# A gated recurrent layer on eight cores: inputs 2 and 3 loaded ahead of Wq, q of three tiles by halves of Wq, three fp32 transposes a pair, the last gates a step later

**Profile.** The page is one execution under the profiler, slowest core; times in us unless marked ns, Lnnn a source line. Parts: engine busy times, 40 slices in busy tenths (PEclk is TensorE's granted clock), DMA queues, the critical chain, the costliest instruction groups (busy, mean ns, idle before and its releaser), DMA issues.

```text
span 546.5 us, 10813 instructions; the slowest of 8 cores (544.3 to 546.5 us)
## 1 busy us (share of the span) xinstructions
PE 509.3 (93%) x2824; PEld 235.4 (43%) x2824; DVE 374.6 (69%) x739; ACT 382.9 (70%) x769; POOL 174.2 (32%) x169
## 2 busy tenths in 40 slices
PE   1569899999999999999999999999999999799996
PEld 1134444444444444444444444444444444334442
DVE  3547758676868686868787877878687557565534
ACT  2242644567888887888888888888888777969521
POOL 8200002132214133333333333424243233634322
PEclk9999999999999999999999999999999999989999
DMA  8999928832446555554556453645333332453332
GB/s 145 236 246 203 174 81 227 161 116 79 127 145 156 155 155 155 132 165 130 154 136 160 91 183 115 158 129 165 108 117 116 116 118 78 155 187 122 124 147 77
DMA packets 25571, 78.50 MB, mean 144 GB/s; under 512 B 7076, under 2 KB 7204, under 8 KB 24744
## 3 DMA queue, kind: packets, MB, share of 16 engines
q1 hardware_dynamic: 22344, 63.13, 39.2%
q0 software_dynamic: 3168, 14.68, 13.7%
HBM read 70.33 MB, written 16.91 MB: 160 GB/s over the span
## 4 chain that ended last, share of the span: by engine, by line
PE 83%; DVE 5%; issue 4%; ACT 4%; DMA 3%; POOL 0%; DVEq 0%; ACTq 0%; POOLq 0%
PE bank L370 26%; PE bank L474 20%; PE bank L491 19%; PE bank L451 4%; PE bank L523 3%; DMA xb<-x 3%; PE bank L496 2%; PE bank L362 2%; PE bank L511 2%; ACT xnt_h L640 1%; PE bank L431 1%; PE bank L533 1%; DVE st L791 1%; DVE st L792 1%; ACT pzb L721 1%
## 5 line engine op out<-in xcount | busy, mean ns | idle before, releaser
L302 POOL TENSOR_TENSOR area<-area 128x1024 f32<-128x1024 f32 x31 | 73.2, 2360 | 260.8 <-DVE area L878 260.8
L491 PE MATMUL bank<-wb_h,xnt_h 128*128 128x512 bf16 x512 | 120.9, 379 | 0.0
L474 PE MATMUL bank<-wvo_h,xnt_h 128*128 128x512 bf16 x512 | 117.9, 383 | 0.9 <-DVE ncsf L907 0.7
L721 ACT ACTIVATE pzb<-pzb,bkc 128x128 f32<-128x128 f32 x256 | 109.8, 517 | 0.0
L474 PEld LDWEIGHTS bank<-wvo_h,xnt_h 128*128 128x128 bf16 x512 | 49.7, 99 | 58.3 <-issue 6.3
L370 PE MATMUL bank<-wq_h,xnt_h 128*128 128x512 bf16 x256 | 64.1, 395 | 11.1 <-ACT xnt_h L640 9.5
L491 PEld LDWEIGHTS bank<-wb_h,xnt_h 128*128 128x128 bf16 x512 | 48.4, 97 | 55.3
L327 POOL TENSOR_SCALAR_AFFINE_SELECT pzb<-pzb 128x1024 f32<-128x1024 f32 x32 | 63.6, 1988 | 19.6 <-DMA pzb<-pzs 19.6
L1002 DVE TENSOR_TENSOR area<-bank,bbc 128x512 f32<-128x512 f32 x64 | 43.4, 681 | 36.0 <-PE bank L496 35.5
L370 PE MATMUL bank<-wk_h,xnt_h 128*128 128x512 bf16 x256 | 60.1, 379 | 1.4 <-DVE q_sb L813 1.1
L370 PE MATMUL bank<-wal_h,xnt_h 128*128 128x512 bf16 x256 | 60.6, 380 | 0.0
(11 more groups left out here) (128 smaller groups left out, 663.1 us busy)
## 6 DMA issues: line engine op xcount, KB each, us to landing
pzb<-pzs SPq DMA_DIRECT2D x32, 512.0 KB, 5.4
area<-x SPq DMA_DIRECT2D x32, 512.0 KB, 3.4
out<-area SPq DMA_DIRECT2D x31, 512.0 KB, 5.9
xb<-x SPq DMA_DIRECT2D x22, 512.0 KB, 5.8
xb<-x POOLq DMA_DIRECT2D x4, 512.0 KB, 24.5
wv_h<-wv POOLq DMA_DIRECT2D x2, 1024.0 KB, 31.5
wo_h<-wo POOLq DMA_DIRECT2D x2, 1024.0 KB, 26.7
wb_h<-wb POOLq DMA_DIRECT2D x2, 1024.0 KB, 15.2
```

Source lines behind the costliest of these rows:

```text
L302: e.tensor_tensor(xr(j), xr(j), tb(j), op=ALU.add).then_inc(s_o, 1)
L474: ins = e.matmul(bank[4 + hf][:], xnt(j, kk), wvo_h[:, co:co + 512], start=(kk == 0), stop=(kk == KCH - 1))
L491: e.matmul(bank[6 + hf][:], xnt(j, kk), wb_h[:, co:co + 512], start=(kk == 0), stop=False)
L721: e.activation(out=t[:, :, h:h + 1], in_=t[:, :, h:h + 1], func=AF.Exp, bias=bkc[:, b + h:b + h + 1]).then_inc(s_wex, 1)
```

**Old kernel.**

- time, median of 3 runs: 547.34 us (547.22 to 547.62)
- profiled execution, its own time: 548.09 us
- its span, slowest of 8 cores: 546.5 us (cores 544.3 to 546.5)
- TensorE matmuls busy: 509.3 us, 93% of the span
- ScalarE busy: 382.9 us, 70%
- VectorE busy: 374.6 us, 69%
- GpSimd busy: 174.2 us, 32%
- TensorE's share of the chain that ended last: 83%

**Reference program.**

```python
# branch 1: per sequence, log-space recurrence over tokens, 8 heads
q = (xn @ W_q.T).reshape(B, S, 8, 64);  k = (xn @ W_k.T).reshape(B, S, 8, 64)
v = xn @ W_v.T
b = (q * k).sum(-1) * SCALE
a = -softplus(xn @ W_alpha_w.T + W_alpha_b).reshape(B, S, 8, 64).sum(-1)
ln_t = logaddexp(a_t + ln_{t-1}, b_t)             # per head
state_t = exp(a_t) * state_{t-1} + exp(b_t) * v_t # kept as log and sign
y_t = (state_t * exp(-ln_t)).sum(heads);  s = y @ W_o.T
# branch 2: base product and 8 routed low-rank products
logits = xn @ router_w.T + router_b;  gating = softmax(logits)
f = xn @ base_w.T + base_b + 2 * einsum(xn @ lora_A, lora_B, gating)
out = x + s * silu(f)
```

**Modification.** Loads: GpSimd issues the loads of tiles 2 and 3 ahead of those of Wq. Head: TensorE transposes tiles 0, 1 and 2, does the first four of eight matmuls of q for these three tiles into three PSUM banks, transposes tile 3, does the second four of the three, and then goes on with q(3), the transpose of tile 4, q(4), and so on; VectorE and ScalarE follow that order. Pairs: the sums of b and a lie in one tile, `ab2`, at different partitions, so one fp32 transpose replaces two; `exp` of `decays` is written to partitions 64 to 103 of `bmp` instead of a tile of its own, so `back` does two fp32 transposes instead of three; VectorE's copy `absb` is split in two. Gates: those of the last two pairs are transposed and copied one step later. The diff, cut:

```diff
--- before.py
+++ after.py
@@ -148,7 +148,9 @@
         def q_bank(i):
-            return bank[4] if i < HEAD and i % 2 == 1 else bank[6]
+            if i < HEAD:
+                return bank[(6, 4, 5, 6, 4, 6)[i]]
+            return bank[6]
         def k_bank(i):
             return bank[5] if i < HEAD and i % 2 == 1 else bank[7]
@@ -240,7 +242,7 @@
             return t if t is not None and t < NS else None
         def xT_tile(i):
-            t = {1: 8, 2: 9, 9: 10}.get(i) if i < L else i + 1
+            t = {1: 8, 3: 9, 9: 10}.get(i) if i < L else i + 1
             return t if t is not None and t < NS else None
@@ -258,6 +260,8 @@
                 e.dma_start(xbuf(i), dx[s, r, :]).then_inc(s_xhead[i], 16)
             e.memset(sg[:], 1.0).then_inc(s_const, 1)
+            load_x(2)
+            load_x(3)
             load_w("wq", dwq, wq_h, 0)
             load_w("wq", dwq, wq_h, 1)
             e.memset(idf[:], 0.0).then_inc(s_const, 1)
@@ -267,19 +271,17 @@
             e.wait_ge(s_const, 3)
             e.tensor_copy(idh[:], idf[:]).then_inc(s_const, 1)
             e.memset(rbx[:], 0.0).then_inc(s_const, 1)
-            for i in range(2, HEAD):
+            for i in range(4, HEAD):
                 load_x(i)
             load_w("wk", dwk, wk_h, 0)
             load_w("wk", dwk, wk_h, 1)
             e.memset(ones_h[:], 1.0).then_inc(s_const, 1)
-            e.memset(av2[:], 0.0).then_inc(s_const, 1)
-            e.memset(bq2[:], 0.0).then_inc(s_const, 1)
+            e.memset(ab2[:], 0.0).then_inc(s_const, 1)
             for i in range(HEAD, L):
                 load_x(i)
             load_w("wal", dwal, wal_h, 0)
             load_w("wal", dwal, wal_h, 1)
             e.memset(bmp[:], 0.0).then_inc(s_const, 1)
-            e.memset(eet[:], 0.0).then_inc(s_const, 1)
             e.memset(pz[:], 0.0).then_inc(s_const, 1)
             e.memset(eer[:], 0.0).then_inc(s_const, 1)
             e.memset(epr[:], 0.0).then_inc(s_const, 1)
@@ -363,22 +365,30 @@
                                       xn_h[:, (i % 2) * D + k * 128:(i % 2) * D + (k + 1) * 128], idh[:])
                 ins.then_inc(s_xT, 1)
-            def proj(dst, i, w_h, name, first=True):
-                for k in range(KCH):
+            def proj(dst, i, w_h, name, first=True, ks=range(KCH)):
+                for k in ks:
                     if i == 0 and k % 4 == 0:
                         wait_w(e, name, k // 4)
                     ins = e.matmul(dst[:], xnt(i, k), w_h[:, k * 512:(k + 1) * 512],
                                    start=(first and k == 0), stop=(k == KCH - 1))
                 return ins
-            def q(i):
+            def q(i, half=None):
+                if half is not None:
+                    if half == 0:
+                        e.wait_ge(s_xnt, i + 1)
+                    ins = proj(q_bank(i), i, wq_h, "wq", ks=range(4 * half, 4 * half + 4))
+                    if half == 1:
+                        ins.then_inc(s_q, 1)
+                    return
                 e.wait_ge(s_xnt, i + 1)
                 if i == HEAD:
                     e.wait_ge(s_lg, HEAD - 2)
                 if i == L:
                     e.wait_ge(s_voa, KCH)
                 elif 2 <= i < L:
-                    e.wait_ge(s_qsb, i - 1 if i < HEAD else i)
+                    e.wait_ge(s_qsb, (i - 2 if i < 5 else 4) if i < HEAD else i)
                 if i - L >= 1:
                     e.wait_ge(s_tb, 2 * (i - L) - 1)
                 proj(q_bank(i), i, wq_h, "wq").then_inc(s_q, 1)
@@ -386,6 +396,9 @@
             def k(i):
                 if i == HEAD:
                     e.wait_ge(s_lg, HEAD)
+                if i == 1:
+                    e.wait_ge(s_qsb, 3)
                 if i == L:
                     e.wait_ge(s_vod, KCH)
                 elif 2 <= i < L:
@@ -541,22 +554,20 @@
                 else:
                     e.wait_ge(s_bkc, p)
                 e.wait_ge(s_bq, 2 * p + 2)
+                e.wait_ge(s_av, 2 * p + 2)
                 bo = (p % RB) * 128
-                e.transpose(bank[2][:, 128:256], bq2[:, bo:bo + 128], idf[:])
-                e.wait_ge(s_av, 2 * p + 2)
-                e.transpose(bank[2][:, 0:128], av2[:, bo:bo + 128], idf[:]).then_inc(s_abT, 1)
+                e.transpose(bank[2][:, 256:384], ab2[:, bo:bo + 128], idf[:]).then_inc(s_abT, 1)
             def back(p):
-                e.wait_ge(s_ab, p + 1)
+                e.wait_ge(s_ab, 2 * p + 2)
                 if p > 0:
                     e.wait_ge(s_g, p)
                 e.wait_ge(s_bmp, p + 1)
+                e.wait_ge(s_ee, p + 1)
                 e.transpose(bank[2][:, 0:128], bmp[:], idf[:])
-                e.wait_ge(s_ee, p + 1)
-                e.transpose(bank[2][:, 128:256], eet[:], idf[:])
                 e.wait_ge(s_pz, p + 1)
-                e.transpose(bank[2][:, 256:384], pz[:], idf[:]).then_inc(s_bk, 1)
+                e.transpose(bank[2][:, 128:256], pz[:], idf[:]).then_inc(s_bk, 1)
             def gates(p):
                 e.wait_ge(s_bkc, p + 1)
@@ -565,22 +576,32 @@
                 e.transpose(gTh[:, 128:256], gx_h[:, 128:256], idh[:]).then_inc(s_gT, 1)
             xT(0)
-            for i in range(HEAD):
-                if i == 0:
-                    xT(1)
-                q(i)
-                if 0 < i < HEAD - 1:
-                    xT(i + 1)
+            xT(1)
+            xT(2)
+            for i in range(3):
+                q(i, 0)
+            xT(3)
+            for i in range(3):
+                q(i, 1)
+            q(3)
+            xT(4)
+            q(4)
+            xT(5)
+            q(5)
             for i in range(HEAD):
                 k(i)
                 if i in (3, 5):
                     xT(HEAD + i // 2 - 1)
             def chains(c):
-                if c % 2 == 0 and 0 <= c // 2 - 2 < NP:
+                if c % 2 == 0 and 0 <= c // 2 - 2 < NP - 2:
                     gates(c // 2 - 2)
                 if c % 2 == 0 and 0 <= c // 2 - 1 < NP:
                     ab_rows(c // 2 - 1)
+                if c % 2 == 1 and NP - 2 <= (c - 5) // 2 < NP:
+                    gates((c - 5) // 2)
                 if c % 2 == 1 and 0 <= c // 2 - 1 < NP:
                     back(c // 2 - 1)
@@ -684,7 +705,7 @@
                     e.wait_ge(s_bk, p)
                 else:
                     e.wait_ge(s_const, NCONST)
-                e.activation(out=eet[0:40, :], in_=bmp[0:40, :], func=AF.Exp,
+                e.activation(out=bmp[64:104, :], in_=bmp[0:40, :], func=AF.Exp,
                              bias=pt[:, 127:128]).then_inc(s_ee, 1)
                 e.wait_ge(s_zt, p + 1)
                 if p > 0:
@@ -735,12 +756,19 @@
             xnt_out(0)
             ln_rstd(2)
             xnt_out(1)
-            for i in range(HEAD):
-                q_out(i)
-                if 2 <= i + 1 < HEAD:
-                    xnt_out(i + 1)
-                if i + 3 < HEAD:
-                    ln_rstd(i + 3)
+            ln_rstd(3)
+            xnt_out(2)
+            xnt_out(3)
+            q_out(0)
+            ln_rstd(4)
+            q_out(1)
+            q_out(2)
+            ln_rstd(5)
+            xnt_out(4)
+            q_out(3)
+            xnt_out(5)
+            q_out(4)
+            q_out(5)
             e.wait_ge(s_rmd, 16)
             e.activation(out=rm_h[:], in_=srm, func=AF.Copy).then_inc(s_rmh, 1)
             ln_rstd(6)
@@ -816,11 +844,11 @@
                 p, s = i // 2, i % 2
                 e.wait_ge(s_prod, i + 1)
                 if i == 0:
-                    e.wait_ge(s_const, 8)
+                    e.wait_ge(s_const, 7)
                 if p >= RB:
                     e.wait_ge(s_abT, p - RB + 1)
-                bo = (p % RB) * 128 + 32 * s
-                e.tensor_reduce(bq2[:, bo:bo + 8].unsqueeze(2),
+                bo = (p % RB) * 128 + 64 + 32 * s
+                e.tensor_reduce(ab2[:, bo:bo + 8].unsqueeze(2),
                                 qs(i).rearrange("p (h w) -> p h w", h=H),
                                 axis=AX.X, op=ALU.add).then_inc(s_bq, 1)
@@ -837,7 +865,7 @@
                 if p >= RB:
                     e.wait_ge(s_abT, p - RB + 1)
                 bo = (p % RB) * 128 + 32 * s
-                e.tensor_reduce(av2[:, bo:bo + 8].unsqueeze(2),
+                e.tensor_reduce(ab2[:, bo:bo + 8].unsqueeze(2),
                                 al(i)[:].rearrange("p (h w) -> p h w", h=H),
                                 axis=AX.X, op=ALU.add, negate=True).then_inc(s_av, 1)
@@ -885,7 +913,7 @@
                     e.wait_ge(s_dpz, 32 * (p - 1))
                 bo = (p % 2) * 120
                 e.tensor_copy(bkc[:, bo:bo + 120].rearrange("p (a n) -> p a n", a=3),
-                              bank[2][:, 0:384].rearrange("p (a n) -> p a n", a=3)[:, :, 0:40]).then_inc(s_bkc, 1)
+                              bank[2][:, 0:192].rearrange("p (a n) -> p a n", a=3)[:, :, 0:40]).then_inc(s_bkc, 1)
             def gates_out(p):
```

(34 more changed lines are left out.)

**Predicted.** TensorE was taken to bound the kernel; gains of 6 us (head), 3.5 (pairs) and 3.6 (last gates) summed to 13 us, giving 534.2 us, taken as 534.5. The range was 530.5 to 539.5 us.

**Effect.** Change in run time: -0.4%.

The changed kernel takes 545.69 us (median) against 547.96 for the kernel before; the ratio is 0.996, with a 95% interval of 0.9944 to 0.9976. It is faster, but by 2.3 us and not by the 13 that were forecast. In some executions of either kernel one die runs at a lower granted clock (in two of these nineteen, 604.5 and 614.6 us, near 0.87), and no ratio or stretch here uses them. The profiled execution took 547.58 us, more than the median.

The account below looks back on a forecast made before the run.

Parts of the forecast that it names:

- The last gates: Last gates' transposes: the 2.58 us wait and slow u behind it go, 4.3 us, less some 0.7 at `back`; gain 3.6 us.
- The head: Before the first k: two inputs loaded ahead of Wq let the last q end near 35 us; gain 6 us.
- VectorE's row of work behind it starts as much earlier: After the head: VectorE's following work was to start earlier by the head's gain, 6 us.
- The pairs: Two fewer fp32 transposes in each of 16 pairs, each costing TensorE 0.11 us; gain 3.5 us.
- The strongest way to the other side: Wq's later arrival leaves the head no shorter, `back` waits 0.6 us in 16 pairs: 549.8 us; chance of slower 0.04.

**Why the prediction was right in its direction and wrong in its size.**

**The main cause.** The kernel gained 2.3 us (ratio 0.996, 0.9944 to 0.9976) and not 13, because VectorE's program decided two waits of TensorE that the forecast took for settled: one that the change made itself, in the alpha stage (the products with W_alpha of the first six tiles), and one that it only moved, in the last steps. With the order of VectorE's program changed at both places, and the rest of the change as it is, the kernel took 536.04 us beside 548.5 for the kernel before (ratio 0.9769): 12.5 us less. That this is near the 13 of the forecast is partly chance: against the kernel before, the last steps give 6.2 us there (91.2 against 97.4) where 3.6 were forecast, and the head 4.7 where 6 were.

**The last gates: the term that failed most.** The forecast took 3.6 us from this: TensorE's wait of 2.58 us at the gates' transposes and the slow u behind it would go. It read the wait as belonging to the transposes. But VectorE has, in one row, the softmax and expansion of the gates, the sum of the recurrence's weights and the copy of u, and the second half of `mix` (the product that joins these weights with u), three short matmuls further on in TensorE's program, needs the last of these. After the change TensorE waited 3.38 us there, the slow u followed as before (5.04 us for what takes 3.62 at full clock), and the stretch from output tile 21 to the end took 97.47 us where it had taken 97.40. With the gates put back into their old step alone it took 98.0 us on the median core against 97.7: the move by itself was worth nothing. With the softmax and the expansion behind the copy of u it took 91.15 us, 6.5 less, and the kernel 538.8 us: the row of work, not the transposes, was what TensorE waited for. Two parts of that row need not stand there. With GpSimd's mask taken from beside the expansion, in the old order, the wait fell from 3.4 to 1.9 us; and for 1.69 us of the row VectorE does nothing, but waits for ScalarE's exp of the gates, which has a table load of 1.28 us ahead of it. By the program the late softmax needs the move of the gates, since in their old step the transposes would wait for an expansion that comes later still; no run tried the late softmax without the move. The forecast's one cost here, that `back` would wait some 0.7 us for the copy of the gates, was right: 0.89 us.

**The head: right where it would end, wrong where it had begun.** The forecast had the last q end near 35 us and took the gain as 6 us. The first k began at 35.2 us on the median core, so that was right (its timing of Wq, near 17 and 21 us, was late: the halves landed at 14.5 to 16.0 and 17.5 to 19.9 us, and the first q stood behind tile 2, which had to be normalised first). But the start was read from the slowest core, where k began at 41.5 us; on the other seven it was 39.4 to 40.5. The mean gain was 4.2 us. And it is less for the kernel's time, which is that of its slowest core: the first k of the eight cores now begins at 34.3 to 38.6 us, so that the latest moved by 2.9. The latest is a core whose granted clock fell to 0.50 again within the head, from 32 to 38.6 us, which none shows in the kernel before; of the six experiments, which have the same head, the traces of three show it, on one core each. That part is read from the traces, and no experiment removed it.

**"VectorE's row of work behind it starts as much earlier": this failed.** It did start earlier, but the change also put three reduces of b, 1.86 us, ahead of the statistics of tile 9 in VectorE's program, and the forecast gave this no term. ScalarE's program has the rstd of tile 9, made from these statistics, ahead of the softplus of tile 0, and TensorE's alpha product of tile 2 needs that softplus. TensorE waited 2.45 us there instead of 0.7, six of eight cores then showed a low clock, and from the first alpha product to the q of tile 6 it took 2.4 us longer than before (20.26 against 17.83). With the old order there, and the transpose of tile 9 at its old place, the stretch took 17.7 us and the kernel 543.5 us.

**The pairs: right.** Two fp32 transposes fewer in a pair were forecast at 0.22 us a pair, from the 0.11 us at which they follow each other and not from their length of 0.27 us. The stretch from the base addition of output tile 0 to that of tile 21 has 21 steps with one transpose fewer each, and fell from 305.32 to 302.78 us, on every core alike: 0.12 us a step, 0.24 a pair.

**The strongest way to the other side did not come.** That the split copy and the merged tile would make `back` wait 0.6 us in every pair is not to be seen in the middle, which lost the transposes' time and gained no wait. Only the first `back` waits so, 0.5 and 0.6 us, in the alpha stage.

**Left open.** From the products Wv*Wo to the first base addition the changed kernel lost 1.2 us more. About 0.5 of it is steady: the median core took 44.0 us before and 44.5 to 44.6 in each of the experiments, of which four have the same program up to there; the rest is in single cores of this one trace, 47.6 us on the slowest. On core 0 the gates there wait 1.39 us for VectorE's copy `bkc`, and VectorE's subtraction for the gates took 1.09 us beside GpSimd's mask where it takes 0.17 alone; this was only read, and the cause stays open.

**What to carry to other kernels.**

A wait in a profile is put down to one instruction, but what it costs is decided by the next thing that TensorE needs from the same engine: before you count a wait as saved, follow the waiter's program to its next wait on that engine, and the releaser's program to when it can serve it. A change that moves a stage earlier must say for every engine what stands ahead of what in that stage's program; an edit of order with no work in it can cost over half of what the stage ahead of it gained (2.4 of 4.2 us here). Where the time is that of the slowest of several cores, take the start of a sum from all of them.

**What the runs showed of the hardware.**

VectorE's two expansions of the gates (two inputs in SBUF) took 0.49 us alone and 2.27 us when GpSimd's mask, which reads and writes SBUF, ran beside them: the first of the two took 2.07 us and ended 0.07 us behind the mask, the second 0.28. The kernel before has the same collision, unseen behind its wait at the gates. VectorE's sum of the weights, with one input, took 1.21 us alone and 1.22 beside GpSimd's addition. The Trainium skill, SBUF — State Buffer, section "Who interferes with whom", says that a VectorE instruction with two SBUF inputs contends with a GpSimd instruction that reads SBUF, and that whichever of the two issues first keeps the shared ports while the other is blocked. The long expansion agrees with the contention; but the records have it starting 0.01 us ahead of the mask, so which of the two was first at the memory is not seen here.

After waits of 2.1 to 3.4 us TensorE's granted clock fell from 1.0 to 0.5 (from 2.4 to 1.2 GHz), but not on every core: beside the same wait of 2.45 us before alpha(2), the stretch from 50 to 60 us had a mean clock of 0.83 on core 5 and 1.00 on core 0. With the head's differences, cores that run the same program ended up to 7.1 us apart.
